# One slot table and one expert pass for two batches, with results scattered straight to the output

### What is the reference?

```python
x = h.reshape(T, D)                        # T = 2048: both batches
probs = softmax(x @ gate_w + gate_b)
idx = argmax(probs); prb = probs[idx]
pos = running count of idx over all tokens - 1
kept = pos < C                             # C = 320
buf = zeros((E, C, D)).at[idx, pos].set(x, mode='drop')
hmid = relu(einsum('ecd,edf->ecf', buf, w1) + b1)    # F = 256
ybuf = einsum('ecf,efd->ecd', hmid, w2) + b2
y = nan_to_num(ybuf[idx, pos] * (prb * kept))
out = h + y
```

### What was edited?

One table in device memory takes the rows of both batches; its rows have 130 values: the normed row (64), the residual (64), the probability and the token's number. Unused slots carry a token number out of range. The expert pass runs once, after both batches' scatters, in plain float32 with no split into high and low parts. Its results are scaled, cleaned and added to the residual in slot order, in two parts a pair, and sent to the output by indirect DMA by token number, five sends a pair. The output is first written with the residual alone, for tokens past capacity. Experts' order in the table changes (`base`), 48 instead of 24 warming matmuls wait for the slots, and the exponential of batch 0 moves to that batch's slot stage. The last turns of the table become (0, 100): all that is left of batch 1.

```diff
+ROW = 2 * D + 2
+EMPTY = 4.0 * B * T
-WARM_BLOCKS, WARM_BLOCK = 6, 4
+WARM_BLOCKS, WARM_BLOCK = 12, 4
-EXPERTS = [[("xt", 0), ("up", 0), ("down", 0), ("xt", 1), ("up", 1), ("down", 1),
-            ("xt", 2), ("xt", 3), ("up", 2), ("up", 3), ("down", 2), ("down", 3), ("gather", 0)],
-           [("warm", i) for i in range(WARM_BLOCKS)] + [("xt", 0)]
-           + sum([[("xt", p + 1)] * (p + 1 < PAIRS) + [("up", p)] + [("down", p - 1)] * (p > 0) for p in range(PAIRS)], [])
-           + [("down", PAIRS - 1), ("gather", 0)]]
+EXPERTS = ([("warm", i) for i in range(WARM_BLOCKS)] + [("xt", 0), ("up", 0), ("xt", 1)]
+           + sum([[("up", p)] + [("down", p - 1), ("send", p - 1)] + [("xt", p + 1)] * (p + 1 < PAIRS) for p in range(1, PAIRS)], [])
+           + [("down", PAIRS - 1), ("send", PAIRS - 1)])
-         (1, 10), (2, 1), (2, 1), (1, 1), (7, 3), (1, 15), (1, 4)]
+         (1, 10), (0, 100)]
@@ sync
-            for b in range(B):
-                sp.wait_ge(d_scatter[b], 16 * NT)
-                if b > 0:
-                    sp.wait_ge(s_xt, PAIRS * b)
...
-                for p in range(PAIRS):
-                    sp.wait_ge(s_yb, PAIRS * b + p + 1)
-                    sp.dma_start(dst[p], yb_sb[:, p, :, :].rearrange("p k d -> p (k d)")).then_inc(d_yb[b], 16)
...
+            sp.wait_ge(d_scatter, 16 * B * NT)
+            held = slots.rearrange("(e n p) d -> e p n d", e=PAIRS, p=64)
+            for p in range(PAIRS):
+                for g in range(2):
+                    sp.dma_start(xb[p][:, :, g, :], held[p][:, g * KS:(g + 1) * KS, 0:D]).then_inc(d_xb[p], 16)
+            for p in range(PAIRS):
+                for g in range(2):
+                    sp.dma_start(extra[64 * g:64 * g + 64, p, :, :], held[p][:, g * KS:(g + 1) * KS, D:ROW]).then_inc(d_extra[p], 16)
+            sp.wait_ge(d_out, 16 * PAIRS * KS)
@@ gpsimd
                     nc.gpsimd.indirect_dma_start(
-                        slots_in[b], bass.IndirectOffsetOnAxis(ap=slot_i[b][:, j:j + 1], axis=0),
-                        h3[b][:, j, :], None, bounds_check=SLOTS - 1, oob_is_err=False).then_inc(d_scatter[b], 16)
+                        slots, bass.IndirectOffsetOnAxis(ap=slot_i[b][:, j:j + 1], axis=0),
+                        rows[b][:, j, :], None, bounds_check=SLOTS - 1, oob_is_err=False).then_inc(d_scatter, 16)
+            def send(b, p):
+                if p == 0:
+                    pool.wait_ge(d_base, 16 * 2 * B)
+                for k, part in enumerate((0, 0, 0, 1, 1)):
+                    pool.wait_ge(s_ys, 2 * p + part + 1)
+                    nc.gpsimd.indirect_dma_start(
+                        out.rearrange("b t d -> (b t) d"), bass.IndirectOffsetOnAxis(ap=tok_i[:, p, k:k + 1], axis=0),
+                        ys[p][:, k, :], None, bounds_check=B * T - 1, oob_is_err=False).then_inc(d_out, 16)
@@ scalar
+                fn(rows[b][:, :, 0:D], h3[b][:, :, :], ACT.Copy).then_inc(s_row, 1)
...
-                if b == B - 1:
-                    for a in range(B):
-                        act.wait_ge(s_dl, a + 1)
-                        fn(ex[a][:, :, :], lg[a][:, :, :], ACT.Exp).then_inc(s_ex, 1)
+                act.wait_ge(s_dl, b + 1)
+                fn(ex[b][:, :, :], lg[b][:, :, :], ACT.Exp).then_inc(s_ex, 1)
@@ vector
+            def send(b, p):
+                a = PCOL["b2"][0] + p * D
+                dve.wait_ge(d_extra[p], 32)
+                link(nc.vector.tensor_copy(tok_i[:, p, :], extra[:, p, :, D + 1]))
+                dve.wait_ge(s_dn, p + 1)
+                src = DNB[p % 2].rearrange("p (k d) -> p k d", d=D)
+                for part, (lo, hi) in enumerate(((0, 3), (3, KS))):
+                    n = hi - lo
+                    y, low, mask, fine = ys[p][:, lo:hi, :], low_[:, 0:n, :], fmask[:, 0:n, :], rep_[:, 0:n, :]
+                    b2 = par[:, a:a + D].unsqueeze(1).to_broadcast([P, n, D])
+                    tt(y, src[:, lo:hi, :], b2, ALU.add).then_inc(s_dnev, 1)
+                    dve.wait_ge(s_dnev, 2 * p + part + 1)
+                    link(tt(y, y, extra[:, p, lo:hi, D:D + 1].to_broadcast([P, n, D]), ALU.mult))
+                    link(tsc(low, y, 0.0, None, ALU.max))
+                    link(stt(y, y, 0.0, low, ALU.min, ALU.add))
+                    tsc(fine, y, 1e4, -1e4, ALU.min, ALU.max)
+                    link(tsc(mask, y, 0.0, 0.0, ALU.mult, ALU.is_equal))
+                    link(nc.vector.copy_predicated(fine, mask, y))
+                    tt(y, fine, extra[:, p, lo:hi, 0:D], ALU.add).then_inc(s_ys, 1)
@@ tensor
             def up(b, p):
...
-                        twice(UPB[n][u][:, 0:CAP], w1_hilo[:, p + PAIRS * g, ts(c)],
-                              xbT_hi[:, n % 2, :, g, :], xbT_lo[:, n % 2, :, g, :]).then_inc(s_up, 1)
+                        mm(UPB[c][g], w1_sb[D * g:D * g + D, p, ts(c)], xT[D * g:D * g + D, p % 2, :],
+                           start=True, stop=True).then_inc(s_up, 1)
```

More of the change, by code:

```diff
@@ L43 @@
 CONSTS = [("ident", P), ("ident97", P), ("upper", P), ("tri", P), ("near", P), ("prev", P),
-          ("grow", 1), ("decay", 1), ("first", NT * NE), ("base", NT * NE), ("halves", 2)]
+          ("grow", 1), ("decay", 1), ("first", NT * NE), ("base", NT * NE), ("halves", 2), ("tok", B * NT)]
 def place(tau):
     return 2 * (tau % 4) + tau // 4
-GROUPS = [(0, 0, 8), (1, 0, 4), (1, 4, 2), (1, 6, 2)]
 RECURRENCE = ([("wo", 0), ("prelu", 0), ("centre", 0), ("norm", 0), ("inverse", 0), ("norm", 1), ("vt", 0), ("vt", 1)]
@@ L94, in batch_stages @@
         out[at:at] = [("hold", i) for i in range(HOLD_BLOCKS)]
-    out += [("prob", 0)] * b + EXPERTS[b] + [("finish", n) for n, group in enumerate(GROUPS) if group[0] == b]
+        out += EXPERTS
     return [(name, b, i) for name, i in out]
@@ L121, with build @@
 CCOL, CWIDTH = columns(CONSTS)
-def build(nc, x2, wa, gammaT, params, consts, w1, w2, out, slots_in, slots_out):
+def build(nc, x2, wa, gammaT, params, consts, w1, w2, out, slots):
     f32, f32r, bf16, i32 = mybir.dt.float32, mybir.dt.float32r, mybir.dt.bfloat16, mybir.dt.int32
@@ L196, in build @@
         et_mean = sb("et_mean", [P, 2])
[L199 to L203, removed]
+        xT = sb("xT", [P, 2, CAP])
+        hm = sb("hm", [P, 2, 2, 2, CAP])
         q_hi = sb("q_hi", [P, T], f32r)
@@ L215, in build @@
         ret, aT, aT2, h3T = flat("ret"), flat("aT"), flat("aT2"), flat("h3T")
-        fin, h, hc, sq, lb, lbc, pq = (small(n) for n in ("fin", "h", "hc", "sq", "lb", "lbc", "pq"))
+        h, hc, sq, lb, lbc, pq = (small(n) for n in ("h", "hc", "sq", "lb", "lbc", "pq"))
         w = in_gamma("w_all", [P, 2, T], 0, None)
@@ L223, in build @@
         vn = [att[b][:, :, :].rearrange("p j (g d) -> p j g d", g=2) for b in range(B)]
[L225 to L229, removed]
+        empty = sb("empty", [P, KS, ROW])
+        flat_, rows_of = "p a t -> p (a t)", "p (k d) -> p k d"
+        spare = [x[0][:, :, :].rearrange(flat_) for x in (wT, w, yT, att)]
+        xb = [spare[p // 3][0:64, p % 3 * 2 * CAP:(p % 3 + 1) * 2 * CAP].rearrange("p (k g d) -> p k g d", g=2, k=KS) for p in range(PAIRS)]
+        extra = sb("extra", [P, PAIRS, KS, ROW - D])
+        ys = [spare[2][:, p * CAP:(p + 1) * CAP].rearrange(rows_of, k=KS) for p in range(PAIRS)]
+        low_, rep_ = (spare[3][:, n * CAP:(n + 1) * CAP].rearrange(rows_of, k=KS) for n in range(2))
+        fmask = spare[3][:, 2 * CAP:3 * CAP].bitcast(i32).rearrange(rows_of, k=KS)
+        tok_i = sb("tok_i", [P, PAIRS, KS], i32)
         h2c = both("h2c", [P, NT, D])
+        rows = both("rows", [P, NT, ROW])
         h3 = both("h3", [P, NT, D])
+        fin = [rows[b][:, :, D:2 * D] for b in range(B)]
         lg = both("lg", [P, NT, NE])
@@ L236, in build @@
         slot_i = both("slot_i", [P, NT], i32)
-        yg = both("yg", [P, NT, D])
         NC = 40
@@ L255, in pcol, with ccol @@
             return par[lo:hi, a:z]
-        def ccol(name):
+        def ccol(name, hi=P):
             a, z = CCOL[name]
-            return cst[:, a:z]
+            return cst[0:hi, a:z]
         DXB = [[M0[b][:, :], M3[b][:, :], ABh[b][0], ABh[b][1]] for b in range(B)]
         DYB = [[ABh[b][0], ABh[b][1], M0[b][:, :], ABh[b][0]] for b in range(B)]
[L264 to L267, removed]
+        XTB = [ABh[0][0][:, 0:CAP], ABh[0][1][:, 0:CAP]]
+        UPB = [[S2[:, 0:CAP], ring2[:, 0:CAP]], [ring2[:, HALF:HALF + CAP], M0[0][:, 0:CAP]]]
+        DNB = [M3[0][:, 0:CAP], R[:, 0:CAP]]
         def over(col, n):
@@ L276, in build @@
         d_gam = [sem(f"d_gam{i}") for i in range(NT)]
[L277 to L281, removed]
+        d_empty, d_base, d_out = sem("d_empty"), sem("d_base"), sem("d_out")
+        d_scatter = sem("d_scatter")
+        d_xb = [sem(f"d_xb{p}") for p in range(PAIRS)]
+        d_extra = [sem(f"d_extra{p}") for p in range(PAIRS)]
         s_set = sem("s_set")
@@ L337, in _ @@
+            every = slots.rearrange("(p r) d -> p (r d)", p=P)
+            for k in range(4):
```

(142 more changed lines are left out.)

65 lines of the change are left out of this document (13 added, 52 removed).

### What does the profiler show before the change?

How to read it: one execution, slowest core, us unless ns; L and a number is a source line. 1 busy time by engine, 2 the same in 40 slices (tenths; PEclk the granted TensorE clock), 3 DMA queues, 4 the chain that set the end, 5 groups by cost and what they waited for, 6 DMA issues and landing times.

```text
span 242.7 us, 3072 instructions
## 1 busy us (share of the span) xinstructions
PE 176.1 (73%) x1174; PEld 129.2 (53%) x1174; DVE 125.6 (52%) x300; ACT 47.1 (19%) x88; POOL 48.2 (20%) x51
## 2 busy tenths in 40 slices
PE   5999980999988199997953987987886926970000
PEld 2553350836467198994942956636775606960000
DVE  2666477667651966458264255353665102774054
ACT  4501122302030135010032020123315003510000
POOL 3004002000036020110000004700066007500470
PEclk9999997799995559999895897596559995996555
DMA  6999910000000000000000000045001146112002
GB/s 171 404 416 236 256 68 1 0 0 3 0 0 0 0 0 3 0 1 4 0 0 0 3 0 11 22 106 113 14 25 36 45 106 139 26 48 86 19 10 46
DMA packets 21006, 14.67 MB, mean 60 GB/s; under 512 B 15662, under 2 KB 19166, under 8 KB 20992
## 3 DMA queue, kind: packets, MB, share of 16 engines
q1 hardware_dynamic: 19968, 13.86, 20.3%
q0 software_dynamic: 1024, 0.63, 1.1%
HBM read 11.23 MB, written 3.67 MB: 61 GB/s over the span
## 4 chain that ended last, share of the span: by engine, by line
PE 62%; DVE 14%; DMA 10%; ACT 5%; issue 4%; POOL 2%; SPq 1%; POOLq 1%; DVEq 0%
PE S L870 7%; PE R L896 7%; PE S L871 5%; DMA slots_out<-yT 4%; DMA wT<-slots_in 3%; PE M L1142 3%; PE AB L1106 3%; PE M L973 3%; PE R L1041 3%; DMA x_sb<-x 2%; DVE xbT_lo L571 2%; PE M L1041 2%; PE R L1142 2%; POOL yg L404 2%; PE S L1011 2%
## 5 line engine op out<-in xcount | busy, mean ns | idle before, releaser
L392 POOL DMA_INDIRECT slots_in<-h,slot_i x16 | 15.8, 986 | 66.8 <-issue 48.2
L607 DVE TENSOR_TENSOR gs<-S,gam 128x512 f32<-128x512 f32 x32 | 21.0, 686 | 8.6 <-issue 5.3
L404 POOL DMA_INDIRECT yg<-slots_out,slot_i x16 | 16.2, 1015 | 34.2 <-issue 18.0
L571 DVE TENSOR_TENSOR xbT_lo<-AB,xbT_hi 128x640 fp32r<-128x640 f32 x8 | 6.6, 825 | 22.5 <-ACT xbT_hi L518 22.5
L896 PE MATMUL R<-gs,v_sb 128*64 128x512 f32 x64 | 17.3, 618 | 0.0
L870 PE MATMUL S<-q_hi,k_hilo 128*128 128x512 f32 x32 | 15.4, 480 | 0.0
L871 PE MATMUL S<-q_lo,k_hilo 128*128 128x512 f32 x32 | 13.5, 422 | 0.0
L973 PE MATMUL M<-w_all 128*128 128x128 f32 x32 | 7.6, 431 | 6.2 <-DVE w_all L697 6.2
L1106 PE MATMUL AB<-cst,wT 128*128 128x128 f32 x30 | 6.7, 379 | 6.9 <-DMA wT<-slots_in 5.1
L870 PEld LDWEIGHTS S<-q_hi,k_hilo 128*128 128x128 f32 x32 | 6.5, 203 | 9.5 <-DVE gs L607 5.7
L518 ACT ACTIVATE xbT_hi<-AB 128x640 fp32r<-128x640 f32 x8 | 5.6, 705 | 29.7 <-PE AB L1106 29.7
(11 more groups left out here) (292 smaller groups left out, 386.9 us busy)
## 6 DMA issues: line engine op xcount, KB each, us to landing
gam<-gammaT SPq DMA_DIRECT2D x8, 512.0 KB, 8.4
wT<-slots_in SPq DMA_DIRECT2D x12, 160.0 KB, 3.2
slots_in<-yg SPq DMA_DIRECT2D x8, 160.0 KB, 2.4
slots_out<-yT SPq DMA_DIRECT2D x8, 160.0 KB
hm_all<-w SPq DMA_DIRECT2D x2, 512.0 KB, 17.4
w_all<-slots_in SPq DMA_DIRECT2D x4, 160.0 KB, 3.4
par<-params SPq DMA_DIRECT2D x1, 596.5 KB, 12.6
x_sb<-x SPq DMA_DIRECT2D x2, 256.0 KB, 3.8
```

The costliest lines, as they stand in the source:

```text
L392: nc.gpsimd.indirect_dma_start(slots_in[b], bass.IndirectOffsetOnAxis(ap=slot_i[b][:, j:j + 1], axis=0), h3[b][:, j, :], None, bounds_chec ...
L404: nc.gpsimd.indirect_dma_start(yg[b][:, j, :], None, slots_out[b], bass.IndirectOffsetOnAxis(ap=slot_i[b][:, j:j + 1], axis=0), bounds_che ...
L571: return tt(dst[half, :], src[half, :], hi[half, :].bitcast(f32), ALU.subtract)
L607: tt(gs[:, n % NG, :], S[UNITS[b, "score", i] % 3], gam[:, s, hs(f)], ALU.mult).then_inc(s_gs, 1)
```

### How long did it take before?

| | |
|---|---|
| three runs | 249.49, 251.09, 246.43 us |
| median | 249.49 us |
| span in the profile (first to last instruction) | 242.7 us |
| TensorE busy | 176.1 us (73%) |
| VectorE busy | 125.6 us (52%) |
| GpSimd busy | 48.2 us (20%) |
| mean granted TensorE clock | 0.813 |
| 16 scatters, mean | 986 ns |
| 16 gathers, mean | 1015 ns |

### What happened to the run time?

New time over old: 0.926, so faster.

The changed kernel takes 229.11 us (median of four: 228.77 to 232.62) against 249.09 us before (median of four: 246.43 to 251.09). The ratio of these medians is 0.920, 20 us less; estimated with the longest executions left out it is 0.926, with a 95% interval of 0.917 to 0.935. The profiled execution took 228.9 us and its span is 227.1 us, so a run is 1.8 us longer than its span. That of before was 242.7 us, which by the same 1.8 us is a run of 244.5 us and shorter than all four timed ones; the spans therefore differ by 15.6 us and not by 20.

What follows compares the result with a forecast made beforehand. Batch 1's serial chain from gate to last sum bounds the kernel's end: first data about 186, rows 196, sends to 222, landing 224.5, span about 226; 17 us off the run gives 232.5, with reloads 233.5 us, 227 to 242 in 8 of 10.

Steps and rivals of the forecast that it cites:

- The store and the queue behind it: Before batch 1's loads and in the tail: batch-0 stores holding the queue go, first load took 8.5 us; 8.5 us store goes.
- The earlier slots: Batch 1's gate and slots: slots at 170 instead of 176, last scatter 180 instead of 185.7, first data at about 186.
- out of that place: Batch 0's pass leaves its place in TensorE's order between batch 1's row transposes and its gate; slots at 170, not 176.
- The sends: GpSimd's tail: 20 sends instead of 8 gathers, 26 us from 196 to 222, then 2.5 us to land: 224.5.
- VectorE's six us a pair: Tail: VectorE's sixteen small operations with the hidden layer take about 6 us a pair, just under GpSimd's 6.5.
- The strongest way to the other side: 520-byte rows and VectorE's shared work make scatters and sends 2 us each, not 1.3; kernel 253 us; slower: 0.04.
- the first finished rows: Start of the expert pass: waking, first up products on a slow clock and first down give finished rows at about 196.
- the sum to 224.5 us: Tail: from first data at about 186, rows at about 196, sends until 222, 2.5 us to land.
- about 226: Whole kernel: the span forecast after the change, down from 242.7 us.
- a microsecond for reloads of ScalarE's function table: Batch 0's early exponential adds function-table reloads on ScalarE, putting the run at 233.5 instead of 232.5 us.
- the change of the span: Whole kernel: span falls from 242.7 to about 226, and the run by the same 17 us, to 232.5.
- the forecast for the kernel without batch 0's pass: Kernel before without batch 0's pass: first load landed at about 186, tail unchanged at 42 us, time 234 to 235, ratio 0.94.

### Why was the prediction right, and where it was off?

The prediction was 233.5 us with a range of 227 to 242; 229.11 us was measured, inside it and 4.4 us under the middle.

**The main cause.** The second expert pass was on the critical path twice: batch 0's pass stood between batch 1's norm and batch 1's loads, and its stores queued before those loads. One pass for both batches takes the distance from batch 1's last norm multiplication to the first data of the last pass from 38.5 to 22.2 us: 10.5 us because the loads are issued earlier, 5.8 us because the first one lands sooner. Taking batch 0's pass out of the kernel before, with batch 1's left in its old form, gave 229.93 us against 248.09 us, ratio 0.927, against 0.920 and 0.929 for the changed kernel in its two measurements. That is most of the gain or all of it: by the shortest executions alone 0.938 stands against 0.926 (95% interval 0.917 to 0.935), so some 3 us may belong to the new form of the pass and the end. This run leaves real work undone and the change does not, which is the point of it: the table has room for all 2,560 slots, so the second pass computed nothing that one pass could not hold.

**The store and the queue behind it.** The prediction said that batch 0's stores held the queue, that the first load took 8.5 us for that, and that another 8.5 us of store leave the tail. Right, and shown: a store whose outer dimension is the two experts ran on two of 16 DMA engines (share 0.13, 49 GB/s). With each store of the kernel before cut in two, one for each expert, it fell from 248.09 to 236.08 us; its load landed in 3.65 us and its last store in 2.15, and these two landings are about 10 of the 12 us. The Trainium skill's page "DMA: Bandwidth & Descriptors", section "Why a DMA increments its semaphore by 16 and not by 1", says that a DMA uses the largest number of engines up to 16 that divides the slowest dimension of both access patterns; by that rule two experts give two engines, and the trace agrees with its share of 0.13.

**The earlier slots.** The prediction put the slots at 170 us, the last scatter at 180 and the first data at 186; 170.7, 180.4 and 185.8 were measured. That the positions fit so well is partly luck: the norm itself came 1.75 us later than in the trace of before, and from there to the first data were 22.2 us where the prediction had 24.1. Its wording, that the change takes the pass "out of that place", reads besides as if the place were the price. It is not: with batch 1's gate and slots put ahead of batch 0's pass in the kernel before, and both passes kept, the slots came 7.2 us earlier relative to the norm and the kernel took 249.31 against 248.09 us. Batch 1's loads then stood behind batch 0's last store, which came later. Here earlier slots pay only when nothing else holds the loads; the work that goes is what pays.

**The sends.** Twenty at 1.3 us, 26 us from 196 to 222: measured 24.5 us between the first and the last start, 1.28 us apart, from 198.4 to 222.9. VectorE's six us a pair, just under GpSimd's, held too (5.5 to 6.1 us between the starts of two pairs). Taking the cleaning out of the changed kernel (230.82 us, ratio 0.930, no gain to be measured) left the sends at the same pace. The strongest way to the other side, scatters and sends at 2 us because of rows of 520 bytes and VectorE's shared work, did not come: scatters took 984 ns with wide rows and 986 ns with narrow ones, sends 983 ns with VectorE busy beside them.

**Where terms were mis-sized.** First, the first finished rows: forecast 196, measured 197.5, where the slow start was dearer than the prediction's 10 us from first data: turn, copy and four up products of each of the first two pairs take 3.7 us, mostly at the lower clock level (granted 0.57 of full speed between 186 and 193 us), against 2.4 us for the third pair (0.92 between 193 and 197.5), and the first down takes 1.7 us instead of 1.4. Second, the end: the first send starts 0.9 us after its rows, which the prediction did not count, and the span ended 4.2 us after the start of the last send, where the prediction had 3.8 (1.3 for the send and 2.5 to land). So the tail came to 41.3 us where the sum to 224.5 us had 38.5, and 42.3 were there before: it gave nearly all of the removed store back. From its 224.5 us the prediction went to a span of "about 226" with no term for the step; without it the span would have been 2.6 us too low and not 1.1. Third, a microsecond for reloads of ScalarE's function table: the reload of 1.28 us at 156.7 lay beside VectorE's reduction, and the root behind it came 1.91 us after the copy ahead of it, against 1.83 before. Nothing in the trace answers to the microsecond that was added. Fourth, and the largest: the prediction took the change of the span, 17 us, from the median of 249.49 us. A run is 1.8 us longer than its span, so the profiled execution of before was one of 244.5 us, 5 us under that median. 226 us of span are a run of 228 us, and 228.9 was measured. The same slip made the forecast for the kernel without batch 0's pass (234 to 235 us, from a span of 228) 4 to 5 us too high. So the parts fit better than the total: a span 1.1 us too low and a step from span to run 5.7 us too large (7.5 us where 1.8 were measured) put it 4.6 us above the profiled execution, 4.4 above the median.

**What stays open.** The changed kernel reached batch 1's last norm multiplication 1.75 us later than before. About 0.3 us of it are perhaps the two small VectorE operations on batch 0's early exponential (a sum and a reciprocal, 0.21 and 0.20 us), which stand ahead of a recurrence step of batch 1; some 1.0 us was there at 127 us already. No run tells it apart: a second trace of the changed kernel has that multiplication at 162.91 us, and two kernels that differ from the one before only behind it have it at 159.65 us (with the stores cut) and at 165.79 us (with the slots moved ahead).

### What carries over to other kernels?

When two passes over a padded table can be one, the gain is the time that the first pass holds ahead of the last loads (here 16 us); check what releases those loads before you pay for an earlier producer. Look at the DMA share while a transfer is alone: 0.13 means two of 16 engines, and one more issue with a better outer dimension took the last store from 8.5 to 2.2 us here. That small edit alone gave 12 of the 20 us, so try it before a rewrite. Compare a span only with a span, and find the distance from span to run before a forecast is put on the median.

In a tail of indirect DMAs count them: here the tail with 20 sends (41.3 us) cost what the one with a slow store, 8 gathers and the last sum did (42.3). With the old tail, its stores cut in two, and batch 0's pass left out, the kernel took 224.41 us where the changed one took 228.74.

### What did the runs show of the hardware?

An indirect DMA of 128 rows kept GpSimd for 0.97 us, with 0.30 us to the next, whether its rows had 256 bytes (986 ns mean) or 520 bytes (984 ns), reading (1015 ns) or writing (983 ns). Its median landing was 2.1 to 2.5 us after its start.

Stores of 160 KB on two engines ran at 49 GB/s; the last, queued behind the one before it, landed 8.5 us after its issue, and a load issued behind two of them took 8.46 us to land. With the stores cut the same load landed in 3.65 us.

An issue on SyncE's queue took 0.45 to 0.66 us, so with eight stores in place of four the last issue started 1.15 us behind its data; the cut won 5.2 us of the chain there, where the landing alone fell by 6.3.
